# Two reorderings in a gated graph network: the state's high part against two normalising blocks, and one set of row statistics against a candidate

**Trace summary.** How to read it: one execution, slowest core, us unless ns; L and a number is a source line. 1 busy time by engine, 2 the same in 40 slices (tenths; PEclk the granted TensorE clock), 3 DMA queues, 4 the chain that set the end, 5 groups by cost and what they waited for, 6 DMA issues and landing times.

```text
span 538.0 us, 7420 instructions
## 1 busy us (share of the span) xinstructions
PE 513.0 (95%) x2288; PEld 421.4 (78%) x2288; DVE 386.1 (72%) x678; ACT 384.7 (72%) x638; POOL 221.2 (41%) x162
## 2 busy tenths in 40 slices
PE   4899999999999999999999999999999999999970
PEld 3688888888888888888888888888888888888760
DVE  3687566675788886665689886567688887667585
ACT  4586777657776778865886877974986677985444
POOL 1144333444335554432345644233445454344442
PEclk9999999999999999999999999999999999999995
DMA  8941464164642256273662156356472155524212
GB/s 300 382 181 60 171 212 166 61 189 147 236 152 80 102 192 224 90 214 118 210 239 78 58 215 214 117 160 190 138 275 79 60 199 179 190 79 147 88 60 82
DMA packets 78896, 85.13 MB, mean 158 GB/s; under 512 B 3768, under 2 KB 61712, under 8 KB 78864
## 3 DMA queue, kind: packets, MB, share of 16 engines
q1 hardware_dynamic: 78864, 84.73, 47.3%
HBM read 64.27 MB, written 20.45 MB: 157 GB/s over the span
## 4 chain that ended last, share of the span: by engine, by line
PE 91%; SPq 2%; DMA 2%; DVE 1%; POOL 1%; issue 1%; ACT 1%; POOLq 0%; DVEq 0%; ACTq 0%
PE p_S L487 40%; PE p_r L497 6%; PE p_r L501 5%; PE p_r L498 5%; PE p_z L497 5%; PE p_z L498 5%; PE p_z L501 5%; PE p_hn L497 3%; PE p_hn L501 3%; PE p_hn L498 3%; PE p_xn L501 3%; PE p_xn L497 3%; PE p_xn L498 3%; DMA adj_in<-in_adj_dram 2%; PE p_tr L435 1%
## 5 line engine op out<-in xcount | busy, mean ns | idle before, releaser
L1243 POOL TENSOR_TENSOR work<-hT,work 128x512 f32<-128x512 f32 x63 | 87.9, 1395 | 264.9 <-ACT work L692 264.9
L487 PE MATMUL p_S<-adj_hi,nat_hi 128*128 128x512 f32 x480 | 187.4, 391 | 0.0
L487 PE MATMUL p_S<-adj_hi,nat_lo 128*128 128x512 f32 x480 | 186.8, 389 | 0.0
L487 PEld LDWEIGHTS p_S<-adj_hi,nat_hi 128*128 128x128 f32 x480 | 90.1, 188 | 18.9 <-DVE nat_lo L870 0.3
L487 PEld LDWEIGHTS p_S<-adj_hi,nat_lo 128*128 128x128 f32 x480 | 90.1, 188 | 18.5
L1115 DVE SCALAR_TENSOR_TENSOR work<-p_hn,bias,work 128x512 f32<-128x512 f32 x62 | 46.5, 749 | 76.3 <-ACT work L692 76.1
L1247 POOL TENSOR_TENSOR work<-work 128x512 f32<-128x512 f32 x63 | 90.1, 1430 | 4.9
L692 ACT ACTIVATE work<-p_r,bsum 128x512 f32<-128x512 f32 x63 | 43.3, 687 | 56.8 <-PE p_r L501 56.6
L906 DVE STREAM_TRANSPOSE work<-hT 128x512 f32<-128x512 f32 x62 | 69.1, 1114 | 2.1
L692 ACT ACTIVATE work<-work,bias 128x512 f32<-128x512 f32 x63 | 45.7, 726 | 31.2 <-DVE work L1119 28.4
L664 ACT ACTIVATE low_words<-adj_in 128x1024 bf16<-128x1024 uint16 x64 | 67.1, 1048 | 1.0
(11 more groups left out here) (141 smaller groups left out, 923.0 us busy)
## 6 DMA issues: line engine op xcount, KB each, us to landing
adj_in<-in_adj_dram SPq DMA_DIRECT2D x72, 512.0 KB, 6.5
bounce<-work SPq DMA_DIRECT2D x62, 256.0 KB, 2.0
low<-bounce SPq DMA_DIRECT2D x62, 256.0 KB, 2.8
x_in<-in_x_dram SPq DMA_DIRECT2D x8, 512.0 KB, 6.7
y<-in_x_dram SPq DMA_DIRECT2D x8, 512.0 KB, 4.3
out_dram<-y SPq DMA_DIRECT2D x7, 512.0 KB, 4.2
out_dram<-y SPq DMA_DIRECT2D x2, 256.0 KB, 2.7
y<-in_L_gnn_w_ih_dram SPq DMA_DIRECT2D x2, 192.0 KB, 6.7
```

The costliest lines, as they stand in the source:

```text
L487: last = nc.tensor.matmul(p_S[h][:, :], part[:, s, j], adj_hi[:, s, j, half(h)], start=(j == 0 and part is nat_hi), stop=(j == NB - 1 and ...
L1243: nc.gpsimd.tensor_tensor(t_sb[:, h], hT[:, s, half(h)], n_sb[:, h], ALU.subtract).then_inc(d_sub, 1)
```

**Old kernel.**

- median of 3 runs: 539.59 us (539.29 to 540.2)
- profiled execution: 539.79 us, its span 538.0 us
- TensorE matmul busy: 513.0 us, 95% of the span, 2288 products
- DVE busy: 386.1 us, 72%
- ACT busy: 384.7 us, 72%
- GpSimd busy: 221.2 us, 41%
- chain that ended last: 91% on TensorE
- TensorE busy from 40 to 490 us: 449.94 of 450 us, granted clock 1.00 in every stretch

**Reference program.**

```python
h = x
for i in range(4):
    hw = jnp.einsum('bnc,cd->bnd', h, weight[i])
    m = jnp.einsum('bjn,bjd->bnd', adj, hw)
    gx, gh = m @ w_ih[i].T + b_ih[i], h @ w_hh[i].T + b_hh[i]
    xr, xz, xn = jnp.split(gx, 3, axis=-1)
    hr, hz, hn = jnp.split(gh, 3, axis=-1)
    r, z = sigmoid(xr + hr), sigmoid(xz + hz)
    n = tanh(xn + r * hn)
    h = (1 - z) * n + z * h
y = x + h * mask[:, :, None]
out = (y - mean(y)) / sqrt(var(y) + 1e-5)        # over the channels
```

**Patch.** On ACT the work of `fill(0)` in steps 3 and 4 loses its two normalising blocks; they run after the high part of the state's second half (`h_high(p, g - 1, 1)`), still ahead of the high part of the second aggregated half (`s_high(p, g, 1)`). On DVE the first statistics of the former pair's first graph (`measure(p - 1, 0, 0)`, in step 0) run after the first half's candidate instead of ahead of its gated product.

```diff
@@ ACT @@
                         if g and checks:
                             check_adj(*checks.pop(0))
+                        if n:
+                            fill_normal(n)
+
+                    def fill_normal(n):
                         if g in (3, 4) and not first:
                             blocks = (range(0, 2), range(0), range(2, 5), range(5, NB))[n]
                             if len(blocks):
@@
                         fill(0)
                     if 1 <= g <= STEPS - 2:
                         h_high(p, g - 1, 1)
+                    fill_normal(0)
                     if early:
                         s_high(p, g, 1)
@@ DVE @@
                     if not first:
-                        if g == 0:
-                            measure(p - 1, 0, 0)
-                        elif g == 1:
+                        if g == 1:
                             measure(p - 1, 0, 1)
@@
                         nc.vector.tensor_tensor(t_sb[:, h], p_xn[:, :], t_sb[:, h], ALU.add).then_inc(t_add, 1)
+                        if h == 0 and g == 0 and not first:
+                            measure(p - 1, 0, 0)
                         if ended and h == 0:
                             residual(*ended, 0)
```

**Estimate beforehand.** TensorE was taken to bound the kernel, with 1.8 us of touchable waits as ceiling. ACT's half gives 0.0 us, p_hn 0.2 to 0.3 us: 539.59 - 0.2 gives 539.4 us, range 538.8 to 540.0.

**After the run.** The edit cost 0.6% of the run time.

The changed kernel takes 542.88 us (median of six runs, 542.15 to 543.19) beside 539.44 us of the kernel before (six runs, the three of above among them, 538.71 to 540.20): a ratio of 1.006, interval 1.0047 to 1.0074 (the ratios here are the recorded ones of the runs; they differ a little from the quotients of the medians). It is 3.4 us slower; the forecast was 539.4 us, 538.8 to 540.0.

What follows compares the result with a forecast made beforehand.

Steps and rivals of the forecast that it cites:

- the residual behind it comes no later: DVE, step 0: the residual behind the moved statistics is not delayed, as the candidate moves up equally; no cost expected.
- The rival: Statistics delay the second half's residual and gated product up to 0.86 us per pair; TensorE waits 2.6 us, 542.2 us; slower 0.04.
- The gain on p_hn: Step 0, three pairs: gated product about 0.75 us sooner, TensorE's p_hn load wait goes; 0.2 to 0.3 us in all.
- ACT's half: Step 4: state's parts about 0.77 us earlier, to nobody's use; sigmoid of p_r and its load's wait unchanged; 0.0 us.

**Why the prediction was wrong.**

The forecast was no change, 539.4 us; the kernel became 3.4 us slower, 542.88 us.

**The main cause** is the residual on DVE. Moving the statistics behind the candidate gave ACT's tanh its input earlier, and with it GpSimd its two products, 0.76 us earlier in the step. They now ran beside the residual, whose four instructions read two tensors in SBUF each, and these stood still: 3.27 us instead of 1.13. After 0.76 us of idle time was used up, 1.3 us reached the low part of the state of the pair's second graph, for which TensorE's weight load then waited 1.4 to 1.5 us in each of three pairs (before: 0.4 us in the last one alone). With GpSimd made to wait until the residual is done, and DVE's order left as changed, the residual took 1.14 us again and the kernel 540.11 us, ratio 1.0005 (0.9995 to 1.0016) to the kernel before.

**The step that failed** is "the residual behind it comes no later, since the candidate moves up by as much as the statistics take". Its start did come no later (3.04 us into the step, 3.03 before). Its end came 2.15 us later. The forecast took an instruction's duration for a constant of the instruction and looked at what the earlier candidate freed on TensorE, not at what it set off on GpSimd. The trace of the kernel before held the warning: a few microseconds further on, the same four instructions for the other half took 2.17 us, beside one GpSimd product, where the first half's took 1.13:

```profile
163.20 1.63 POOL L1247 TENSOR_TENSOR work<-work 128x512 f32<-128x512 f32 x1
...
163.59 2.17 DVE L922 SCALAR_TENSOR_TENSOR y<-low,mask,y 128x128 f32<-128x128 f32 x4
```

**The rival was near in time for another reason.** Named as the strongest way to the other side was 2.6 us, or 542.2 us, because the statistics would hold back the residual and the second gated product by their own 0.86 us. With the residual exchanged with the statistics, so that the same work stood at the same place, a pair in which the residual was over by GpSimd's start took 16.34 us from the first sigmoid of one step to that of the next, against 16.36 before. The statistics cost nothing there; the overlap does. (That kernel as a whole took 543.48 us: in its two other pairs the residual had to wait for its data from the DMA and so ran beside GpSimd again, 2.17 and 3.27 us.) The forecast also gave this side too little: it did not ask how much slack the low part in step 1 had, and that was next to none.

**The gain on p_hn** was right in kind: the three waits of 0.2 us ahead of p_hn are gone after the change. From the first sigmoid of p_r in step 0 to the aggregate's first high part of step 1 the second pair became 0.05 us shorter (11.71 against 11.76 us), the third 0.06 and the last 0.09: 0.2 us in all, of the size that the forecast gave it. The 3.4 us are what is left after this gain.

**ACT's half** was right. The state's high part came 0.77 us earlier, the sigmoid of p_r started when it did before, and the load's wait of 0.4 us stayed. With ACT's half alone the kernel took 540.11 us, ratio 1.0011 (0.9997 to 1.0026), no difference that can be told; with DVE's half alone 543.44 us, ratio 1.0064.

**What to carry to other kernels.**

When an operation is moved up, follow what it releases on every engine, and ask what that will run beside; here a candidate 0.8 us earlier on DVE sent GpSimd into DVE's next four instructions. Look for the same instruction with two durations in the trace: 1.13 and 2.17 us for the same residual tells that its time depends on its neighbour. And read the slack at the next operand that TensorE takes from the moved engine: with none, as here, every delay goes to the end.

**What the runs showed of the hardware.**

**DVE and GpSimd exclude each other in part.** Each GpSimd product of two SBUF tensors that fell into the residual cost it one standstill: none 1.13 us, one 2.17 us, two 3.27 us for the four instructions. In the changed kernel's second pair the residual's first instruction began 0.15 us ahead of GpSimd's first product and took 0.34 us as ever. The second ended at 158.68, just after that product (158.53), the third at 160.04, just after the next product (159.88): one residual instruction got through between the two. The row statistics, with one input in SBUF, took 0.86 us alone and 0.87 beside GpSimd. The Trainium skill, page "SBUF — State Buffer", section "Who interferes with whom", states that a DVE instruction with two SBUF inputs contends with a GpSimd instruction that reads SBUF, while one with at most one SBUF input does not, outside the 2-port perf modes; these rows agree. The Trainium skill, same page, section "Summary: rules for kernel authors", states that in such a pair the second one to issue blocks until the first is done; the second instruction, which began 0.10 us after GpSimd's first product, agrees, while the third and the next product have the same start, 158.60.

**A wait of TensorE can cost more than itself.** In the kernel in which DVE worked the residual ahead of the statistics, TensorE stood for 1.90 us in the last pair. From its timeline:

```profile
422.60 0.74 PE L501 MATMUL p_r<-hT_lo,wh_hi 128*128 128x512 f32 x1 [1.90 <-DVE hT_lo L875]
...
426.12 0.40 PE L498 MATMUL p_r<-S_hi,wx_lo 128*128 128x512 f32 x1
```

From its windows view (stretch, its length and TensorE's busy time in us, products, granted clock, DMA share, GB/s):

```profile
420.00:422.00 2.00, 0.70 (x4) 1.00 0.44 131
422.00:424.00 2.00, 1.40 (x4) 0.67 0.35 131
424.00:426.00 2.00, 2.00 (x6) 0.50 0.30 90
426.00:428.00 2.00, 2.00 (x10) 0.98 0.14 41
```

After it the granted clock was 0.50, that is 1.2 instead of 2.4 GHz, and products came 0.43 us apart instead of 0.23, until about 426: the eight products from 422.60 to 426.12 took 3.52 us instead of 1.8, 1.7 us lost on top of the wait. From the first sigmoid of one step to that of the next it took 20.07 us in that pair, against 16.72 in the same pair of the kernel before. In the changed kernel the product that needs the late low part stood for 0.96 us in the second pair and for 1.09 us in the last, and the clock stayed at 1.00 both times.
